# Attention softmax: the reciprocal of the row sums, as two ScalarE activations instead of a VectorE RECIPROCAL

## The chip, the cores and the metric

One Trainium2 chip, 8 cores. Each core computes one batch element (4096 tokens of width 1024) with the same program, and the cores exchange nothing. The metric is the device time of the slowest core in microseconds (us), lower is better.

## The reference, cut to what matters

```python
def ln(x): return (x - mean(x)) / sqrt(var(x) + 1e-5)          # over the last axis

def attn(x, gamma, beta, Wq, Wk, Wv, Wo):                      # 16 heads of 64
    x = ln(x) * gamma + beta
    q, k, v = heads(x @ Wq), heads(x @ Wk), heads(x @ Wv)
    scores = einsum('bhqd,bhkd->bhqk', q * s, k * s)           # s*s = 1/8
    weights = softmax(scores)
    return merge(einsum('bhqk,bhkd->bhqd', weights, v)) @ Wo

x = latents                                                    # (8, 4096, 1024)
x = x + ln(attn(ln(x), ...))
x = x + ln(ffn(ln(x), ...))                                    # token shift, sigmoid gate, relu^2
```

The division of the softmax by the sum of each row's exponentials is the part that the change touches.

## The kernel before, in words

The program is written out by hand: each operation is put into one of five queues (sync, scalar, vector, tensor, gpsimd) by `ph.op`, and `ph.wait` puts a semaphore wait into one queue. Every engine runs its queue strictly in the order in which the Python code emits it. `ph.drain` makes an engine finish what it has begun.

It has three parts: projections to q, k and v (before about 690 us in the trace), the attention (to about 3376 us), and the feed-forward part after it.

The attention runs over 8 query chunks of 512 queries (`qc`), in each over 8 pairs of heads (`pj`), and in each pair over 32 key tiles of 128 keys (`kt`). That is 64 pair iterations with the running number `idx`, and 2048 key tiles. One key tile is:

- TensorE, L782: two matmuls (one for each head) put the scores of 128 keys by 512 queries into two banks of `ps_sc`. There are two such double banks, used in turn, so that scores can run at most two tiles ahead of the exponentials.
- ScalarE, L858: one ACTIVATE takes the exponential of both heads' scores (128x1024) into `exp_sb`, which has two slots as well.
- TensorE, L848: two matmuls add the previous tile's exponentials times `v` into `ps_o`. `v` has a 65th column of ones per head, so that row 64 of `ps_o` gets the sum of the exponentials.

In TensorE's queue the scores of tile kt stand ahead of the `ps_o` matmuls of tile kt-1. The `ps_o` matmuls of the last tile (31) of a pair, here called the tail (L871), are put behind the scores of tile 0 of the next pair. At the end of a chunk the tail is emitted behind one half of an output projection (`p3a_T_ec`, L629) instead, where there is one (from the second chunk on).

After the 32 tiles VectorE waits for the tail, copies the two heads' `ps_o` (65x512) into `stage` (L885), which frees `ps_o`, and takes the reciprocal of row 64 in place, one RECIPROCAL of 1x512 for each head (L890). TensorE then spreads that row over 64 partitions by a matmul with ones (`ps_bc`, L901). It is called "pending" in the code, and is emitted at tile 8 of the next pair, but right behind the tail at the end of a chunk. VectorE multiplies `stage` by it (L910) and SyncE stores the result to HBM (L917).

From the second chunk on, the output projection and both layer norms of the previous chunk are spread over the pairs and emitted at tile 8 (`p3a_*`). Among them are small ACTIVATEs of one element per partition on ScalarE: Ln and then Exp with scale -0.5, for the reciprocal square root (L660 and L663, L697 and L700), with a drain between the two.

The lines that matter here, L880 to L896 of the kernel before:

```python
ph.wait("vector", s_mm2, mm2_chk)
...
for r2 in range(2):
    ph.op("vector", ... e.tensor_copy(stage_sb[si][0:65, :], ps_o[r2][0:65, :]), inc=s_aev)
ps_o_free_chk[idx] = s_aev.n
ph.drain("vector")
for r2 in range(2):
    ph.op("vector", ... e.reciprocal(stage_sb[si][64:65, :], stage_sb[si][64:65, :]), inc=s_rec)
rec_chk = s_rec.n
...
ph.wait("tensor", s_rec, rec_chk)     # in "pending", ahead of the ps_bc matmuls
```

These lines are emitted after all 32 tiles of a pair and ahead of tile 0 of the next.

Of the kernel before, what the change touches and what calls it, by code (L numbers as in the profile page):

```python
# [9 lines left out]
AF = mybir.ActivationFunctionType  # L10
# [43 lines left out]
def build_nc(S=4096, D=1024, H=16, dh=64):  # L54
# [25 lines left out]
    with ExitStack() as top:  # L80
        E = top.enter_context

        def sem(name):
            return Sem(E(nc.semaphore(name)))
# [32 lines left out]
        s_aev = sem("s_aev")  # L117
# [17 lines left out]
        stage_sb = [P(nc.sbuf_tensor(f"stage{i}", [128, 512], F32)) for i in range(4)]  # L135
# [19 lines left out]
        ph = Emit()  # L155
# [236 lines left out]
        for j2 in range(2 * NP):  # L392
# [12 lines left out]
                                               scale=0.5, bias=cln8_sb[:]), inc=s_s)  # L405
# [172 lines left out]
        ps_o_free_chk = {}  # L578
# [171 lines left out]
        for qc in range(QC):  # L750
# [8 lines left out]
            for pj in range(NP):  # L759
                idx = attn_iter  # L760
                pi = idx % 2
# [123 lines left out]
                          e.tensor_copy(stage_sb[si][0:65, :], ps_o[r2][0:65, :]), inc=s_aev)  # L885
                ps_o_free_chk[idx] = s_aev.n
                ph.drain("vector")
                for r2 in range(2):
                    ph.op("vector", lambda e, si=pi * 2 + r2:
                          e.reciprocal(stage_sb[si][64:65, :], stage_sb[si][64:65, :]),  # L890
                          inc=s_rec)
                rec_chk = s_rec.n

# [367 lines left out]
```

How the kernel before makes its waits and increments, by code:

```python
    def op(self, eng, fn, inc=None, k=1):  # L31
        if inc is not None:
            self.q[eng].append(lambda e, fn=fn, s=inc.h, k=k: fn(e).then_inc(s, k))
            inc.n += k
        else:
            self.q[eng].append(fn)
# [1 line left out]
    def wait(self, eng, sem, val=None):  # L38
        v = sem.n if val is None else val
        if v > 0:
            self.q[eng].append(lambda e, s=sem.h, v=v: e.wait_ge(s, v))
```

## Time and profile before

| what | us |
|---|---|
| three timed runs | 4088.42, 4232.49, 4262.14 (median 4232.49) |
| the profiled execution | 4086.56 |
| span of its slowest core (core 2), first to last instruction | 4084.8 |
| spans of the eight cores | 4068.7 to 4084.8 |
| TensorE busy, ScalarE busy, VectorE busy | 2874.4, 2470.0, 1464.4 |
| attention part, first exponential to last VectorE multiply | about 692 to 3377 |

The engines are PE (TensorE), PEld (its weight loads), ACT (ScalarE), DVE (VectorE), POOL (GpSimd) and SP (SyncE, DMA issue). A matmul that is called busy may be waiting for its turn in the array, so that PE's busy time is not its work at peak. In a timeline "x2" after an entry means two instructions in a row merged into one line, and "[1.14 <-PE ps_sc L782]" means that the engine was idle for 1.14 us before, until that operation released it. Two ACTIVATEs in a row overlap a little, so a merged pair takes less than two single ones.

### The profile page before, as it was taken

What the parts mean: (1) busy time and instruction counts of PE and PEld (TensorE: products, weight loads), DVE (VectorE), ACT (ScalarE), POOL (GpSimd) and SP (SyncE); (2) the same over time, 40 slices, a digit from 0 to 9 for tenths busy, and PEclk for the clock granted to TensorE, in tenths of its full rate; (3) what the DMA queues carried; (4) which work ended last, traced back from release to release, by engine and by line L of the source; (5) the groups of instructions that cost most, each with busy time, mean ns of one, the idle gap of its engine ahead of it and who ended that gap; (6) DMA issues with size and microseconds to landing.
All of it is one profiled execution on the core that took longest, in us unless ns stands there. A gap on an engine that the chain in (4) does not pass through costs nothing.

```text
span 4084.8 us, 40073 instructions; the slowest of 8 cores (4068.7 to 4084.8 us)
## 1 busy us (share of the span) xinstructions
PE 2874.4 (70%) x12324; PEld 878.8 (22%) x12324; DVE 1464.4 (36%) x1969; ACT 2470.0 (60%) x2643; POOL 107.7 (3%) x201
## 2 busy tenths in 40 slices
PE   0477759777777777777777777777777772367675
PEld 0133323221222122122122212212212210122232
DVE  3466653212232232333323233232322324345544
ACT  3300002887888788788788978878878880143333
POOL 1011000000000000000000000000000001000000
PEclk9999979999999999999899999999999996688887
DMA  7511123000000100100100010000010004424131
GB/s 184 144 49 46 42 45 80 3 10 20 14 21 20 37 28 16 31 25 21 33 21 24 18 37 28 16 32 24 21 38 16 25 11 105 74 68 87 52 103 62
DMA packets 173284, 176.73 MB, mean 43 GB/s; under 512 B 112656, under 2 KB 137232, under 8 KB 173088
## 3 DMA queue, kind: packets, MB, share of 16 engines
q1 hardware_dynamic: 145792, 100.71, 10.0%
q0 software_dynamic: 22688, 65.07, 5.9%
q10 hardware_dynamic: 4608, 8.39, 0.6%
q8 instruction: 116, 1.90, 0.2%
q14 instruction: 80, 0.66, 0.1%
HBM read 96.49 MB, written 67.14 MB: 40 GB/s over the span
## 4 chain that ended last, share of the span: by engine, by line
PE 43%; ACT 31%; DVE 10%; issue 9%; DMA 2%; SPq 2%; DVEq 2%; ACTq 1%; POOL 0%; POOLq 0%
ACT exp_sb L858 28%; PE ps_o L848 15%; PE ps_sc L782 9%; PE ps_sc L356 6%; PE ps_sc L509 3%; PE ps_w L629 2%; PE ps_k L1117 2%; PE ps_bcj L901 2%; DVEq L44 2%; SPq L1032 2%; PE ps_wo L1091 2%; DVE stage L890 1%; DVE sq_sb L311 1%; DMA wk_sb<-wk 1%; DVE xrT_sb L1063 1%
## 5 line engine op out<-in xcount | busy, mean ns | idle before, releaser
L858 ACT ACTIVATE exp_sb<-ps_sc,bias_cols 128x1024 bf16<-128x1024 f32 x2048 | 2180.6, 1111 | 643.1 <-PE ps_sc L782 641.2
L848 PE MATMUL ps_o<-exp_sb,v_sb 128*65 128x512 bf16 x3968 | 1190.6, 381 | 497.2 <-ACT exp_sb L858 417.4
L782 PE MATMUL ps_sc<-qtc_sb,kT_sb 64*128 64x512 bf16 x4096 | 802.8, 389 | 1.1 <-DVE v_sb L519 1.1
L885 DVE COPY stage<-ps_o 65x512 f32<-65x512 f32 x128 | 82.2, 682 | 1594.5 <-PE ps_o L871 1594.5
L848 PEld LDWEIGHTS ps_o<-exp_sb,v_sb 128*65 128x65 bf16 x3968 | 281.4, 108 | 1047.9 <-issue 1043.2
L890 DVE RECIPROCAL stage<-stage 1x512 f32<-1x512 f32 x128 | 419.5, 3315 | 5.8
L782 PEld LDWEIGHTS ps_sc<-qtc_sb,kT_sb 64*128 64x128 bf16 x4096 | 195.7, 93 | 851.9 <-issue 851.9
L1091 PE MATMUL ps_wo<-wrt_sb,xrT_sb 128*128 128x512 bf16 x512 | 130.0, 416 | 137.4 <-DVE xkT_sb L1072 86.1
L402 ACT ACTIVATE nmag_sb<-prod_sb 1x8 f32<-1x8 f32 x1 | 0.2, 208 | 371.9 <-DVE prod_sb L398 371.9
L1151 PE MATMUL ps_wo<-wvt_sb,kact_sb 128*128 128x512 bf16 x512 | 134.1, 426 | 112.7 <-DVE gg_sb L1172 100.4
L629 PE MATMUL ps_w<-wo_sb,at_sb 128*128 128x512 bf16 x512 | 141.8, 427 | 75.2 <-DVE wo_sb L637 66.0
L356 PE MATMUL ps_sc<-xat_sb,wq_sb 128*128 128x512 bf16 x512 | 123.6, 403 | 81.1 <-DMA xat_sb<-xa_h 81.1
L910 DVE TENSOR_TENSOR attnb<-stage,ps_bcj 64x512 bf16<-64x512 f32 x128 | 87.7, 685 | 170.0 <-PE ps_bcj L901 168.0
L356 PE MATMUL ps_sc<-xat_sb,wk_sb 128*128 128x512 bf16 x512 | 123.4, 403 | 0.0
L901 PE MATMUL ps_bcj<-stage,ones128f 1*64 1x512 f32 x256 | 75.9, 670 | 66.9 <-DVE stage L890 66.9
L509 PE MATMUL ps_sc<-wv_sb,xat_sb 128*128 128x512 bf16 x512 | 113.0, 384 | 4.3 <-DVE wv_sb L483 4.3
L1117 PE MATMUL ps_k<-xkT_sb,wkt_sb 128*128 128x512 bf16 x512 | 111.8, 379 | 0.0
L1091 PEld LDWEIGHTS ps_wo<-wrt_sb,xrT_sb 128*128 128x128 bf16 x512 | 52.4, 105 | 215.4 <-issue 169.5
L1184 ACT ACT_TABLE_LOAD x8 | 10.3, 1283 | 146.3 <-DVE mv L1181 146.3
L1151 PEld LDWEIGHTS ps_wo<-wvt_sb,kact_sb 128*128 128x128 bf16 x512 | 53.4, 107 | 193.4 <-issue 150.0
L1132 DVE TENSOR_TENSOR kact_sb<-k_sb 128x512 bf16<-128x512 bf16 x64 | 27.2, 425 | 171.0 <-ACT k_sb L1127 171.0
L629 PEld LDWEIGHTS ps_w<-wo_sb,at_sb 128*128 128x128 bf16 x512 | 49.9, 105 | 178.7 <-issue 142.4
(115 smaller groups left out, 1638.2 us busy)
## 6 DMA issues: line engine op xcount, KB each, us to landing
x_sb<-x SPq DMA_DIRECT2D x64, 512.0 KB, 4.9
x_h<-x1r_sb POOLq DMA_DIRECT2D x32, 512.0 KB, 2.9
x1c_sb<-x_h POOLq DMA_DIRECT2D x8, 2048.0 KB, 18.0
out<-ob_sb SPq DMA_DIRECT2D x8, 2048.0 KB, 10.6
xa_h<-xa_sb ACTq DMA_DIRECT2D x32, 256.0 KB, 4.6
qt_h<-qstage POOLq DMA_DIRECT2D x64, 128.0 KB, 2.2
qtc_sb<-qt_h SPq DMA_DIRECT2D x16, 512.0 KB, 5.0
attn_h<-attnb SPq DMA_DIRECT2D x128, 64.0 KB, 2.2
```

Source lines behind the costliest of these rows:

```text
L356: e.matmul(ps_sc[:, b * 512:(b + 1) * 512], w[:, c * D + o * 128: c * D + o * 128 + 128], xat_sb[:, (pxt * CT + c) * 512:(pxt * CT + c + 1 ...
L509: e.matmul(ps_sc[:, b * 512:(b + 1) * 512], xat_sb[:, (pxt * CT + c) * 512 + it * 128: (pxt * CT + c) * 512 + it * 128 + 128], wv_sb[:, c ...
L629: e.matmul(ps_w3[:], at3_sb[:, c * 512 + it * 128: c * 512 + it * 128 + 128], wo_sb[:, c * D + ec * 512: c * D + ec * 512 + 512], start=st ...
L782: e.matmul(ps_sc[:, (bp + r2) * 512:(bp + r2 + 1) * 512], kT_sb[lo:lo + 64, pj * S + kt * 128: pj * S + (kt + 1) * 128], qtc_sb[lo:lo + 64 ...
L848: e.matmul(ps_o[r2][0:65, :], v_sb[:, (kt - 1) * HW + hh * 65: (kt - 1) * HW + hh * 65 + 65], exp_sb[:, (bpo + r2) * 512:(bpo + r2 + 1) * ...
L858: e.activation(exp_sb[:, bp * 512:(bp + 2) * 512], ps_sc[:, bp * 512:(bp + 2) * 512], AF.Exp, bias=bias_cols[:, pj:pj + 1], scale=0.125),
L890: e.reciprocal(stage_sb[si][64:65, :], stage_sb[si][64:65, :]),
L901: e.matmul(ps_bc[r2], ones128f[64:65, :], stage_sb[si][64:65, :], start=True, stop=True, tile_position=(64, 64 * r2)), inc=s_bct)
L910: e.tensor_tensor(attnb_sb[si][:], stage_sb[si][0:64, :], ps_bc[r2], ALU.mult), inc=s_amu)
L1091: e.matmul(ps_wo[ppw][:, ec * 512:(ec + 1) * 512], xrT_sb[:, (pp * CT + c) * 512 + it * 128: (pp * CT + c) * 512 + it * 128 + 128], wrt_sb ...
L1117: e.matmul(ps_k3[ppk][:], wkt_sb[:, c * D + o * 128: c * D + o * 128 + 128], xkT_sb[:, (pp * CT + c) * 512:(pp * CT + c + 1) * 512], start ...
L1151: e.matmul(ps_wo[ppw][:, ec * 512:(ec + 1) * 512], kact_sb[:, c * 512 + it * 128: c * 512 + it * 128 + 128], wvt_sb[:, c * D + ec * 512: c ...
```

## The change

The two RECIPROCALs of a pair leave VectorE's queue. ScalarE's queue gets, behind the 32nd exponential of the pair and ahead of the first of the next, a wait for both copies into `stage`, Ln of row 64 for both heads, a drain, and Exp with scale -1 of the same row for both heads, since 1/s = exp(-ln s). The second pair of ACTIVATEs raises the semaphore `s_rec` that the RECIPROCALs raised. Nothing else is changed. The lines behind it move down by six (the ps_bc matmuls are L907 and the multiply L916).

```diff
                 ps_o_free_chk[idx] = s_aev.n
                 ph.drain("vector")
+                ph.wait("scalar", s_aev, ps_o_free_chk[idx])
                 for r2 in range(2):
-                    ph.op("vector", lambda e, si=pi * 2 + r2:
-                          e.reciprocal(stage_sb[si][64:65, :], stage_sb[si][64:65, :]),
+                    ph.op("scalar", lambda e, si=pi * 2 + r2:
+                          e.activation(stage_sb[si][64:65, :], stage_sb[si][64:65, :], AF.Ln))
+                ph.drain("scalar")
+                for r2 in range(2):
+                    ph.op("scalar", lambda e, si=pi * 2 + r2:
+                          e.activation(stage_sb[si][64:65, :], stage_sb[si][64:65, :], AF.Exp,
+                                       scale=-1.0),
                           inc=s_rec)
                 rec_chk = s_rec.n
```

ScalarE's queue at the start of the attention, with the semaphores that each instruction waits for (`s_sct` is raised by the scores, `s_mm2` by the tail, `s_aev` by the copies, `s_v` by other work of VectorE). First the kernel before:

```order
L858 ACTIVATE exp_sb<-ps_sc,bias_cols 128x1024 [waits s_sct,s_v]
L858 ACTIVATE exp_sb<-ps_sc,bias_cols 128x1024 [waits s_sct] x31
L858 ACTIVATE exp_sb<-ps_sc,bias_cols 128x1024 [waits s_sct,s_v]
L858 ACTIVATE exp_sb<-ps_sc,bias_cols 128x1024 [waits s_sct,s_mm2]
L858 ACTIVATE exp_sb<-ps_sc,bias_cols 128x1024 [waits s_sct] x30
```

The same place in the changed kernel:

```order
L858 ACTIVATE exp_sb<-ps_sc,bias_cols 128x1024 [waits s_sct,s_v]
L858 ACTIVATE exp_sb<-ps_sc,bias_cols 128x1024 [waits s_sct] x31
L891 ACTIVATE stage<-stage 1x512 [waits s_aev]
L891 ACTIVATE stage<-stage 1x512
L895 ACTIVATE stage<-stage 1x512 x2
L858 ACTIVATE exp_sb<-ps_sc,bias_cols 128x1024 [waits s_sct,s_v]
L858 ACTIVATE exp_sb<-ps_sc,bias_cols 128x1024 [waits s_sct,s_mm2]
L858 ACTIVATE exp_sb<-ps_sc,bias_cols 128x1024 [waits s_sct] x30
```

Four ACTIVATEs and one wait now stand between the last exponential of each pair and the first of the next, 64 times.

VectorE's queue at the same place, two pairs of the first chunk, before:

```order
 L885 COPY stage<-ps_o 65x512 x2
-L890 RECIPROCAL stage<-stage 1x512 x2
-L910 TENSOR_TENSOR attnb<-stage,ps_bcj 64x512 x2
-L885 COPY stage<-ps_o 65x512 x2
-L890 RECIPROCAL stage<-stage 1x512 x2
-L910 TENSOR_TENSOR attnb<-stage,ps_bcj 64x512 x2
```

In the changed kernel the rows of L890 are gone from it, and copies and multiplies follow each other. TensorE's queue and the two DMA queues hold the same instructions in the same order as before.

## Rows read from the trace of the kernel before

**Rows 1.** The page: head, and the chain that ended last, by line

```profile
span 4084.8 us, 40073 instructions; the slowest of 8 cores (4068.7 to 4084.8 us)
...
ACT exp_sb L858 28%; PE ps_o L848 15%; PE ps_sc L782 9%; PE ps_sc L356 6%; PE ps_sc L509 3%; PE ps_w L629 2%; PE ps_k L1117 2%; PE ps_bcj L901 2%; DVEq L44 2%; SPq L1032 2%; PE ps_wo L1091 2%; DVE stage L890 1%; DVE sq_sb L311 1%; DMA wk_sb<-wk 1%; DVE xrT_sb L1063 1%
```

**Rows 2.** Groups by line: instruction, count, busy us, mean ns, idle before it

```profile
L858 ACT ACTIVATE exp_sb<-ps_sc,bias_cols 128x1024 bf16<-128x1024 f32 x2048 | 2180.6, 1111 | 643.1 <-PE ps_sc L782 641.2 <-issue 0.4
...
L1127 ACT ACTIVATE k_sb<-ps_k 128x512 bf16<-128x512 f32 x64 | 38.2, 597 | 69.0 <-PE ps_k L1117 69.0
...
L1184 ACT ACT_TABLE_LOAD x8 | 10.3, 1283 | 146.3 <-DVE mv L1181 146.3
...
L663 ACT ACTIVATE rs<-rs 128x1 f32<-128x1 f32 x32 | 6.5, 203 | 2.2
...
L890 DVE RECIPROCAL stage<-stage 1x512 f32<-1x512 f32 x128 | 419.5, 3315 | 5.8
```

**Rows 3.** Timeline, ScalarE around the change of pairs at 1850 us

```profile
1849.49 2.18 ACT L858 ACTIVATE exp_sb<-ps_sc,bias_cols 128x1024 bf16<-128x1024 f32 x2 [0.15 <-PE ps_sc L782]
1851.82 1.11 ACT L858 ACTIVATE exp_sb<-ps_sc,bias_cols 128x1024 bf16<-128x1024 f32 x1 [0.15 <-PE ps_sc L782]
1854.07 2.12 ACT L858 ACTIVATE exp_sb<-ps_sc,bias_cols 128x1024 bf16<-128x1024 f32 x2 [1.14 <-PE ps_sc L782]
...
1860.64 0.28 ACT L660 ACTIVATE rs<-mv,ceps_sb 128x1 f32<-128x1 f32 x1
1860.99 0.20 ACT L663 ACTIVATE rs<-rs 128x1 f32<-128x1 f32 x1
1861.10 1.10 ACT L858 ACTIVATE exp_sb<-ps_sc,bias_cols 128x1024 bf16<-128x1024 f32 x1
```

**Rows 4.** The same change of pairs: VectorE's copies, and TensorE

```profile
1850.75 0.59 PE L871 MATMUL ps_o<-exp_sb,v_sb 128*65 128x512 bf16 x2 [0.35 <-ACT exp_sb L858]
...
1851.28 0.39 PE L782 MATMUL ps_sc<-qtc_sb,kT_sb 64*128 64x512 bf16 x2
...
1851.52 1.28 DVE L885 COPY stage<-ps_o 65x512 f32<-65x512 f32 x2 [25.27 <-PE ps_o L871]
...
1853.06 0.59 PE L848 MATMUL ps_o<-exp_sb,v_sb 128*65 128x512 bf16 x2 [1.39 <-ACT exp_sb L858]
```

**Rows 5.** Timeline, ScalarE behind a chunk's end, at 1351 us

```profile
1350.78 2.12 ACT L858 ACTIVATE exp_sb<-ps_sc,bias_cols 128x1024 bf16<-128x1024 f32 x2 [18.39 <-PE ps_sc L782]
...
1360.09 2.10 ACT L858 ACTIVATE exp_sb<-ps_sc,bias_cols 128x1024 bf16<-128x1024 f32 x2
```

**Rows 6.** Timeline, the end of the first chunk, at 1000 to 1021 us

```profile
1000.61 6.55 DVE L890 RECIPROCAL stage<-stage 1x512 f32<-1x512 f32 x2
...
1007.42 1.97 PE L901 MATMUL ps_bcj<-stage,ones128f 1*64 1x512 f32 x4 [8.36 <-DVE stage L890]
...
1010.37 2.12 ACT L858 ACTIVATE exp_sb<-ps_sc,bias_cols 128x1024 bf16<-128x1024 f32 x2 [12.04 <-PE ps_sc L782]
...
1013.30 1.11 ACT L858 ACTIVATE exp_sb<-ps_sc,bias_cols 128x1024 bf16<-128x1024 f32 x1 [0.81 <-PE ps_sc L782]
...
1020.72 2.12 ACT L858 ACTIVATE exp_sb<-ps_sc,bias_cols 128x1024 bf16<-128x1024 f32 x2 [0.15 <-PE ps_sc L782]
```

**Rows 7.** Stretches: us, busy of PE, PEld, DVE, ACT, POOL, PEclk, DMA share, GB/s

```profile
807.60:810.90 3.30, 3.30 (x10) 0.58 (x8) 3.30 (x2) 1.57 (x2) 0.00 (x0) 0.50 0.00 0
...
1007.40:1015.70 8.30, 7.01 (x20) 1.26 (x20) 1.37 (x2) 4.10 (x4) 0.00 (x0) 0.50 0.31 93
...
692.00:3376.00 2684.00, 2059.80 (x8888) 541.06 (x8884) 785.21 (x680) 2196.29 (x2156) 33.86 (x63) 0.98 0.08 23
```

**Rows 8.** Waits: who waited for whom, us, times, longest

```profile
PE ps_bcj L901 <- DVE stage L890: 66.9, 8, 8.4
```

**Rows 9.** Timeline, ScalarE behind VectorE's small result, at 3384 us

```profile
3384.10 0.21 DVE L653 BATCH_NORM_AGGREGATE mv<-st 128x2 f32<-128x12 f32 x1
...
3384.41 0.29 ACT L660 ACTIVATE rs<-mv,ceps_sb 128x1 f32<-128x1 f32 x1 [20.25 <-DVE mv L653]
```

## The prediction

> **What bounds the kernel now.** I read the page first. Its chain of what ended last goes 28% through the exponentials of L858 and 24% through the matmuls L848 and L782, and only 1% through a line that handles the row sums, L890 [rows 1]. So the attention stage, 2684 of the 4084.8 us of the span [rows 1, 7], is what counts. Next the groups by line: 2048 exponentials take 2180.6 us and ScalarE idles 643.1 us ahead of them, nearly all for scores. The 128 RECIPROCALs take 3315 ns each, 419.5 us in all [rows 2]. That is a large sum, but on VectorE, which is busy for 785 us of the 2684 [rows 7]. Then the timeline. Within a pair of heads the exponentials come two by two, 2.12 us for a pair, with 0.15 us of waiting [rows 3]: ScalarE is busy for 2.12 of each 2.27 us and is the pace-setter, while TensorE follows. Any time that ScalarE spends between two exponentials is therefore time of the kernel, unless an idle stretch nearby gives it back.
>
> Who waits for the reciprocals? The waits answer: TensorE's `ps_bc` matmuls wait for L890 in 8 places, 66.9 us together [rows 8]. These are the 8 ends of a query chunk, where `ps_bc` stands right behind the tail. At the other 56 changes of pairs `ps_bc` is emitted eight tiles later, and no wait for L890 is listed there. So the RECIPROCALs are hidden 56 times and on the path 8 times.
>
> **What the change removes.** At a chunk's end the first RECIPROCAL starts at 1000.61 and the `ps_bc` matmuls start at 1007.42, 6.81 us later, of which 6.55 are the two RECIPROCALs and 0.26 the handing over [rows 6]. In their place come two Ln, a drain and two Exp. No row shows a 1x512 ACTIVATE. The nearest is L1127, 512 elements per partition, 597 ns. The ends are L663 with one element, 203 ns, and L858 with 1024, 1111 ns [rows 2]. I take 597, which has the right length. Two ACTIVATEs in a row overlap by 0.10 us (2 x 1.111 - 2.12), so a pair takes 1.09, and the drain between Ln and Exp leaves 0.07 us (from 1860.64 + 0.28 = 1860.92 to 1860.99) [rows 3]. Together 1.09 + 0.07 + 1.09 = 2.25 us, and 0.26 for the handing over: 2.51 instead of 6.81. I book -4.30 us x 8 = -34 us. Behind it VectorE's multiply, the second half of the projection and the scores follow as before, each waiting for the one ahead, so the gain should come through in full.
>
> **What the change adds, at the 56 other changes of pairs.** The wait for the copies stands in ScalarE's queue behind exponential 31 and ahead of exponential 0 of the next pair, and all that queue stands behind it. Today exponential 31 (the first of the two at 1849.49) ends at 1850.60 and exponential 0 has begun 0.04 us before that, since its scores were ready [rows 3]. With the change it comes in this order:
>
> 1. From the end of exponential 31 the tail matmuls start at 1850.75, the copies run from 1851.52 to 1852.80 [rows 4]: 2.20 us.
> 2. VectorE's result reaches ScalarE after 0.10 us (3384.31 to 3384.41) [rows 9].
> 3. Ln, Ln, drain, Exp, Exp: 2.25 us as above, less 0.10 of overlap with the next exponential.
>
> Exponential 0 so starts 2.20 + 0.10 + 2.15 = 4.45 us after the end of exponential 31, 4.49 us later than today.
>
> Some of this comes back. Today ScalarE idles 1.14 us ahead of exponential 2, since TensorE may not begin the new `ps_o` until the copies have freed it: it starts at 1853.06, 0.26 us behind the end of the copies [rows 3, 4]. With the change the copies are long done by then, as behind a chunk's end. From exponential 0 to exponential 8 is 10.54 us in the first case (1850.56 to 1861.10) [rows 3] and 9.31 us in the second (1350.78 to 1360.09) [rows 5]. That gives back 1.23 us, and nothing further: two double banks of scores are all that TensorE can run ahead, and once ScalarE is at its pace of 0.15 us idle in a pair, there is nothing left to catch up with. Net 3.26 us x 56 = +183 us.
>
> **What it does to TensorE's clock.** In the new gap TensorE has issued the scores of tiles 0 and 1 and then waits for exponential 0: today it stops at about 1851.67 and starts at 1853.06, 1.39 us [rows 4]; then it would start about 1850.60 + 4.45 + 1.11 + 0.1 = 1856.3, after 4.6 us without work. At the first chunk's end, after 8.36 us without work, the granted clock is 0.50, its 1.2 GHz level, until 1015.70 [rows 6, 7], and exponential 0 to 8 takes 10.35 us (1010.37 to 1020.72) instead of 9.31, so a slow start costs 1.04 us. A shorter gap can do it too: just behind the change of pairs at 805 us the clock is 0.50 for 3.3 us [rows 7]. So I take it that 4.6 us lowers the clock nearly every time: 1.04 x 56 = +58 us. A part of it is paid today already. A mean clock of 0.98 in 2684 us is 107 us at half clock; the chunk ends with some 10 us each make 80 of them, the other 27 are 8 stretches like the one at 807.60 [rows 7]: -8 us. The Trainium skill (TensorE: Matmul & The Clock Gate, "HAM oscillation") says that a TensorE which waits between bursts is throttled again and starts each burst cold; this trace shows it at the chunk ends, and by that rule the change pays at all 56 places.
>
> **The sum.** +183 + 58 - 8 - 34 = +199 us. From the profiled execution's 4086.56 us that is 4286 us, 4.9% more. The profiled execution lies at the low end of the runs shown (4088.42 to 4262.14, median 4232.49); on the median the same addition would give 4431. What VectorE saves, 419.5 us, counts for nothing beyond the 34: it idles for 25.27 us before each copy [rows 4], so the copies start no earlier. `ps_bc` at tile 8 waits for `s_rec` some 10 us after it is raised, and the stores and their DMAs move with the multiplies.
>
> The unknown price is that of one 1x512 ACTIVATE, four of them at all 64 places. At 203 ns the sum falls by 0.394 x 4 x 64 = 101 us, to 4185; at 1111 ns it rises by 0.514 x 256 = 132 us, to 4418.
>
> **The rivals.**
>
> - *The clock stays up.* 4.6 us may be too short, where 8.36 was long enough. For it speaks that most of today's gaps of 1.39 us do not lower the clock (0.98 over the stage) [rows 7]; against it that some do, with a third of the new gap. Then the 58 - 8 us fall away: 4236 us. Chance 0.12.
> - *The clock costs twice as much.* The slow stretch may last past exponential 8, or come again at tile 8 beside `ps_bc`. Another 1.04 x 56: 4344 us. Chance 0.13.
> - *Table loads.* Ln and Exp could each need a load of ScalarE's tables. A load takes 1283 ns in the feed-forward part, where sigmoid and Ln alternate [rows 2]; two for each of 64 pairs would add 164 us: 4450 us. Against it: L660 (Ln), L663 (Exp) and L858 follow each other within 0.1 us with no load between them [rows 3]. Chance 0.05. The Trainium skill (ScalarE: Activation LUTs, "What ACT_TABLE_LOAD costs") puts a switch with its drain at 2.66 us, which would make it 340 us by an estimate from that page; the same page lists one set that holds both functions, and the rows agree.
> - *Not slower.* ScalarE idles 643 us ahead of its exponentials [rows 2]. If the path at the 56 places ran through TensorE and not through ScalarE, the added 4.49 us would fill idle time that is there anyway, and only the gain at the 8 chunk ends would be left: 4086.56 - 34 = 4053 us. It decides from the point at which more than 3.9 of the 4.49 us are taken up (34 / 56 = 0.6 may be left over). The idle time within a pair speaks for it: 16 waits of 0.15 us are 2.4 us. Against it stands that each of these is the time from one exponential's end through four matmuls to the next, so it doesn't shrink when ScalarE is late, and all that has been seen to come back is 1.23 us. Chance 0.03.
>
> **How the numbers follow.** The forecast has 0.65, the rivals 0.12, 0.13, 0.05 and 0.03, and 0.02 is for something unseen. The predicted time is 4286 us. The low end, 4200, lies below the case without the clock and near that of the cheapest ACTIVATE; the high end, 4440, takes in the doubled clock cost and the dearest ACTIVATE, and also the case that the changed kernel's time is taken where today's median lies (4431). About 2% is what a measurement of this kernel can tell from no change, that is 85 us. To stay within it, the net cost at each of the 56 places would have to be under 2.1 us instead of the 4.2 that I sum up. That leaves 0.03 for the same, 0.01 for faster and 0.96 for slower.
>
> **What would show it.** In the changed kernel's profile: two groups of 128 ACTIVATEs of 1x512 at some 0.6 us each and no table loads before 3400 us; ScalarE waits of about 2.3 us for VectorE's copies, once for each pair; TensorE's longest common wait in front of L848 at 4.6 us instead of 1.39; more stretches at clock 0.50 in the attention, and a mean under 0.98; idle time before the `ps_bc` matmuls at the chunk ends down from 8.36 to about 4.1 us; VectorE's busy time down by 420 us. The forecast is wrong if exponential 0 starts much sooner than 4.4 us after exponential 31, if the distance to exponential 8 is not between 9.3 and 10.4 us, or if the chunk ends shrink by other than 4.3 us.

## The result and the profile after

| | before | after |
|---|---|---|
| median of 10 timed runs each | 4090.45 | 4372.38 |
| profiled execution | 4086.56 | 4324.62 |
| span of its slowest core | 4084.8 | 4322.9 |
| ratio | | 1.0583, 95% interval 1.0569 to 1.0596 |

Executions in which the cores of a die run at a lower clock than they otherwise do are left out of every ratio below, and of the rows of a profiled execution that was one of them only the cores of the other die are used; they came up in 2 of the 10 runs before and in 5 of the 10 after, which is why the medians lie further apart than the ratio says. The change costs 238 us (4322.9 - 4084.8). Forecast were 199 us, 4286, in the range of 4200 to 4440.

The page of the kernel after: busy times, and its groups of instructions that answer to [rows 2] and [rows 8] (busy us, mean ns, idle before).

```profile
span 4322.9 us, 40235 instructions; the slowest of 8 cores (4305.7 to 4322.9 us)
...
PE 2970.5 (69%) x12230; PEld 888.9 (21%) x12324; DVE 1044.7 (24%) x1841; ACT 2623.9 (61%) x2899; POOL 107.8 (2%) x201
...
L858 ACT ACTIVATE exp_sb<-ps_sc,bias_cols 128x1024 bf16<-128x1024 f32 x2048 | 2188.1, 1111 | 577.6 <-PE ps_sc L782 571.2
L848 PE MATMUL ps_o<-exp_sb,v_sb 128*65 128x512 bf16 x3968 | 1270.4, 403 | 658.3 <-ACT exp_sb L858 584.7
...
L891 ACT ACTIVATE stage<-stage 1x512 f32<-1x512 f32 x128 | 73.1, 617 | 152.9 <-DVE stage L885 152.9
...
L907 PE MATMUL ps_bcj<-stage,ones128f 1*64 1x512 f32 x256 | 75.8, 669 | 33.6 <-ACT stage L895 33.6
```

VectorE's busy time fell by 420 us, just what the RECIPROCALs took, and the kernel is slower: a busy time that goes away is worth nothing by itself. ScalarE has 128 ACTIVATEs at L891 (and as many at L895) of 617 ns, and waits 152.9 us for the copies, 2.39 us for each pair. The wait of `ps_bc` at the chunk ends went from 66.9 [rows 8] to 33.6 us. L848 is the other row to look at. Of the kernel before it reads:

```profile
L848 PE MATMUL ps_o<-exp_sb,v_sb 128*65 128x512 bf16 x3968 | 1190.6, 381 | 497.2 <-ACT exp_sb L858 417.4
```

Its mean went from 381 ns to 403, and its wait for exponentials from 417 to 585 us. The first is the clock (the experiments below show it), the second the new gap.

An inner change of pairs after the change, ScalarE, against [rows 3]:

```profile
1859.80 1.12 ACT L858 ACTIVATE exp_sb<-ps_sc,bias_cols 128x1024 bf16<-128x1024 f32 x1 [0.16 <-PE ps_sc L782]
1863.21 1.14 ACT L891 ACTIVATE stage<-stage 1x512 f32<-1x512 f32 x2 [2.29 <-DVE stage L885]
1864.42 1.14 ACT L895 ACTIVATE stage<-stage 1x512 f32<-1x512 f32 x2
1865.59 2.12 ACT L858 ACTIVATE exp_sb<-ps_sc,bias_cols 128x1024 bf16<-128x1024 f32 x2
1868.52 1.12 ACT L858 ACTIVATE exp_sb<-ps_sc,bias_cols 128x1024 bf16<-128x1024 f32 x1 [0.82 <-PE ps_sc L782]
1870.06 1.11 ACT L858 ACTIVATE exp_sb<-ps_sc,bias_cols 128x1024 bf16<-128x1024 f32 x1 [0.42 <-PE ps_sc L782]
1871.59 2.12 ACT L858 ACTIVATE exp_sb<-ps_sc,bias_cols 128x1024 bf16<-128x1024 f32 x2 [0.42 <-PE ps_sc L782]
```

TensorE at the same place, against [rows 4], and the stretch behind it (us, busy of PE, PEld, DVE, ACT, POOL, PEclk, DMA, GB/s):

```profile
1861.59 0.39 PE L782 MATMUL ps_sc<-qtc_sb,kT_sb 64*128 64x512 bf16 x2
1866.84 1.03 PE L848 MATMUL ps_o<-exp_sb,v_sb 128*65 128x512 bf16 x2 [4.87 <-ACT exp_sb L858]
1867.81 0.60 PE L782 MATMUL ps_sc<-qtc_sb,kT_sb 64*128 64x512 bf16 x2
```

```profile
1866.80:1871.40 4.60, 4.56 (x12) 0.87 (x12) 0.00 (x0) 3.14 (x3) 0.00 (x0) 0.50 0.00 0
```

Read it from the top: exponential 31 ends at 1860.92, 2.29 us go by until the copies' result is there, the four ACTIVATEs take until 1865.56, and exponential 0 starts at 1865.59, 4.67 us behind exponential 31. TensorE had nothing to do for 4.87 us, and then runs 4.6 us at a granted clock of 0.50, the lower of its two levels (1.2 GHz): two `ps_o` matmuls take 1.03 us instead of 0.59. ScalarE sees that as waits of 0.82 and 0.42 us, where a fast TensorE makes it wait 0.15 for each two exponentials.

The starts of the 2048 exponentials give the same for all places. These four numbers are used for every run below, in us, all means on one core (the eight cores of a run differ by 0.1 to 0.2 us in "0 to 8" and "8 to 31"):

- pause: from the end of exponential 31 to the start of exponential 0, 56 inner changes of pairs
- 0 to 8: from the start of exponential 0 to that of exponential 8, the same 56
- ends: the same as pause at the chunk ends, from the second on
- time: of the whole execution that was profiled

| kernel | pause | 0 to 8 | ends | time |
|---|---|---|---|---|
| before | -0.01 | 10.61 | 18.2 | 4086.6 |
| after | 4.67 | 10.82 | 14.3 | 4324.6 |

4.68 + 0.21 = 4.89 us at 56 places are 274 us. Tiles 8 to 31 got 0.16 us shorter (28.55 to 28.39), -9. The eight chunk ends give -28 by the experiment with these alone, and -32 by the rows. That is 233 to 237 of the 238.

### The profile page after: what moved, and what is told of

Its sections match the earlier page's. It is cut to its first block, busy times and chain, and to the rows that moved or that the text cites. A ratio compares the mean times of both kernels' runs of the same rounds, so it can differ in the third digit from the quotient of the medians.

```text
span 4322.9 us, 40235 instructions; the slowest of 8 cores (4305.7 to 4322.9 us)
## 1 busy us (share of the span) xinstructions
PE 2970.5 (69%) x12230; PEld 888.9 (21%) x12324; DVE 1044.7 (24%) x1841; ACT 2623.9 (61%) x2899; POOL 107.8 (2%) x201
## 4 chain that ended last, share of the span: by engine, by line
PE 44%; ACT 30%; DVE 9%; issue 9%; DVEq 3%; DMA 2%; SPq 2%; ACTq 2%; POOL 0%; POOLq 0%
ACT exp_sb L858 25%; PE ps_o L848 17%; PE ps_sc L782 9%; PE ps_sc L356 6%; PE ps_sc L509 3%; DVEq L44 2%; PE ps_w L629 2%; PE ps_k L1123 2%; SPq L1038 2%; PE ps_bcj L907 2%; PE ps_wo L1097 1%; ACT stage L895 1%; ACTq L44 1%; DVE sq_sb L311 1%; DMA wk_sb<-wk 1%
## 5 line engine op out<-in xcount | busy, mean ns | idle before, releaser
L848 PE MATMUL ps_o<-exp_sb,v_sb 128*65 128x512 bf16 x3968 | 1270.4, 403 | 658.3 <-ACT exp_sb L858 584.7
L782 PE MATMUL ps_sc<-qtc_sb,kT_sb 64*128 64x512 bf16 x4096 | 837.2, 406 | 1.1 <-DVE v_sb L519 1.1
L848 PEld LDWEIGHTS ps_o<-exp_sb,v_sb 128*65 128x65 bf16 x3968 | 290.8, 112 | 1237.6 <-issue 1233.0
L916 DVE TENSOR_TENSOR attnb<-stage,ps_bcj 64x512 bf16<-64x512 f32 x128 | 87.7, 685 | 824.6 <-PE ps_bcj L907 822.6
L891 ACT ACTIVATE stage<-stage 1x512 f32<-1x512 f32 x128 | 73.1, 617 | 152.9 <-DVE stage L885 152.9
L907 PE MATMUL ps_bcj<-stage,ones128f 1*64 1x512 f32 x256 | 75.8, 669 | 33.6 <-ACT stage L895 33.6
L356 PEld LDWEIGHTS ps_sc<-xat_sb,wq_sb 128*128 128x128 bf16 x512 | 51.2, 103 | 152.7 <-issue 101.7
```

Source lines behind the costliest of these rows:

```text
L356: e.matmul(ps_sc[:, b * 512:(b + 1) * 512], w[:, c * D + o * 128: c * D + o * 128 + 128], xat_sb[:, (pxt * CT + c) * 512:(pxt * CT + c + 1 ...
L782: e.matmul(ps_sc[:, (bp + r2) * 512:(bp + r2 + 1) * 512], kT_sb[lo:lo + 64, pj * S + kt * 128: pj * S + (kt + 1) * 128], qtc_sb[lo:lo + 64 ...
L848: e.matmul(ps_o[r2][0:65, :], v_sb[:, (kt - 1) * HW + hh * 65: (kt - 1) * HW + hh * 65 + 65], exp_sb[:, (bpo + r2) * 512:(bpo + r2 + 1) * ...
L907: e.matmul(ps_bc[r2], ones128f[64:65, :], stage_sb[si][64:65, :], start=True, stop=True, tile_position=(64, 64 * r2)), inc=s_bct)
L916: e.tensor_tensor(attnb_sb[si][:], stage_sb[si][0:64, :], ps_bc[r2], ALU.mult), inc=s_amu)
```

## The experiments

**The wait alone and the work alone.** One kernel keeps the RECIPROCALs on VectorE and adds only the wait, the other adds only four ACTIVATEs on spare rows of `stage` (set to 1 at the start, not shown), with no wait. Both do it at all 64 places.

```diff
                 ps_o_free_chk[idx] = s_aev.n
                 ph.drain("vector")
+                ph.wait("scalar", s_aev, ps_o_free_chk[idx])
```

```diff
                 ph.drain("vector")
+                for r2 in range(2):
+                    ph.op("scalar", lambda e, r2=r2:
+                          e.activation(stage_sb[r2][96:97, :], stage_sb[r2][96:97, :], AF.Ln))
+                ph.drain("scalar")
+                for r2 in range(2):
+                    ph.op("scalar", lambda e, r2=r2:
+                          e.activation(stage_sb[r2][96:97, :], stage_sb[r2][96:97, :], AF.Exp,
+                                       scale=-1.0))
```

> The kernel before, with the added wait of ScalarE for both copies, but the reciprocals still on VectorE. Theory (the added cost is the time that ScalarE's queue stands still between exponential 31 and exponential 0, less what comes back ahead of exponential 2, plus what the idle TensorE loses in clock): exponential 0 starts 2.3 us after the end of exponential 31 instead of -0.01; the 1.2 us ahead of exponential 2 come back, and the clock takes between 0 and 1.5 us, so +1.1 to +2.6 us at each of 56 places, 4150 to 4235 us, with about 4190 in the middle. The chunk ends stay at 18.3 us (12.0 for the first). Rival (a wait without work is free, since ScalarE would stand still ahead of exponential 2 anyway): under 4110 us.

> The kernel before, with two Ln, a drain and two Exp of 1x512 on spare rows of stage between exponential 31 and exponential 0, without a wait; the real reciprocals stay on VectorE, so the result doesn't use these four. The wait alone cost +129 us (exponential 0 2.41 us after exponential 31, exponential 0 to 8 at 10.5 us). Theory (what counts is the length of ScalarE's pause, whatever fills it): the pause is 2 x 1.14 + 0.07 = 2.35 us less an overlap, the same as with the wait, so 4195 to 4220 us. The two alone then add up to about 258 us, and the change, which has both at the inner places, shows 271 there: additive, since each pays part of the clock. Rival (work on ScalarE costs more or less than an equal wait, for instance since the wait hides VectorE's copies and the work doesn't): outside 4180 to 4235 us.

| kernel | pause | 0 to 8 | ends | time |
|---|---|---|---|---|
| wait alone | 2.41 | 10.5 | 18.6 | 4220.6 |
| work alone | 2.40 | 10.45 | 18.6 | 4213.2 |

ScalarE in each of the two kernels, at an inner change of pairs (the first row of each is exponential 31):

```profile
1858.44 1.11 ACT L858 ACTIVATE exp_sb<-ps_sc,bias_cols 128x1024 bf16<-128x1024 f32 x1 [0.16 <-PE ps_sc L782]
1861.96 2.12 ACT L858 ACTIVATE exp_sb<-ps_sc,bias_cols 128x1024 bf16<-128x1024 f32 x2 [2.40 <-DVE stage L885]
```

```profile
1859.10 1.11 ACT L860 ACTIVATE exp_sb<-ps_sc,bias_cols 128x1024 bf16<-128x1024 f32 x1 [0.16 <-PE ps_sc L784]
1860.24 1.14 ACT L892 ACTIVATE stage<-stage 1x512 f32<-1x512 f32 x2
1861.45 1.14 ACT L896 ACTIVATE stage<-stage 1x512 f32<-1x512 f32 x2
1862.61 2.12 ACT L860 ACTIVATE exp_sb<-ps_sc,bias_cols 128x1024 bf16<-128x1024 f32 x2
```

Against the profiled execution of before the wait costs 134 us and the work 127. (The ratio of the work alone is 1.034, interval 1.027 to 1.041; the wait alone has none. Three of its six runs lie within 2 us of 4221.) The rows of the two are nearly the same: 2.41 and 2.40, 10.5 and 10.45. So a pause of 2.4 us costs the same whether ScalarE waits in it or works in it, though only one of them does anything for the result. "A wait alone is free" is out.

The expectation above has the two add up to the inner places of the whole change (258 against 271). Before I had the result of the wait I had expected the opposite: that they fall short by one payback of 1.2 us a place, some 67 us. They fall short by much less: 134 + 127 = 261 against 265, or 245 against 265 by the three rows at the 56 places. This is not because the parts are independent. In each kernel alone "0 to 8" is 10.5: about 1.3 us come back and about 1.2 us are lost to the clock, so that a pause of 2.4 us costs little more or less than its own length. The whole change gets the 1.3 back once and loses 1.5 to the clock (10.82). That the sums lie so close is in part luck.

**Filling the gap of TensorE.** If the loss in "0 to 8" is the clock, matmuls whose results nobody uses must bring it back. They are put behind the scores of tile 1 at the 56 inner places, first 16, then 22 of them, and write to the `ps_bc` bank while it is free.

```diff
+                        if kt == 1 and idx >= 1 and pj != 0:
+                            ph.wait("tensor", s_amu, 2 * (idx - 1))
+                            for _f in range(22):
+                                ph.op("tensor", lambda e, pj=pj:
+                                      e.matmul(ps_bcj[:, :],
+                                               kT_sb[0:64, pj * S: pj * S + 128],
+                                               qtc_sb[0:64, pj * 512:(pj + 1) * 512],
+                                               start=True, stop=True))
                         if kt == 1 and idx >= 1:
                             ph.wait("tensor", s_aev, ps_o_free_chk[idx - 1])
```

> The changed kernel, with 16 more matmuls (64x128 by 64x512, results unused, written to the ps_bc bank while it is free) in TensorE's queue behind the scores of tile 1, at the 56 inner changes of pairs: 16 x 0.213 = 3.4 us of work in a gap of 4.87 us. Theory (exponential 0 to 8 takes 10.82 us instead of 9.3 because the clock is at 0.50 after the gap): it comes back to 9.3 to 9.6 us, the mean clock of the attention from 0.92 to 0.97 or more, and the time to 4240 to 4260 us. Rival (the 1.5 us come from something else, such as the new place of the ACTIVATEs): 10.8 us and about 4325 us, or more where the added matmuls delay the next ones.

> The changed kernel with 22 instead of 16 added matmuls in TensorE's gap, 22 x 0.216 = 4.75 of 4.87 us, so that hardly any idle time is left. With 16 the gap kept 1.42 us and a stretch at clock 0.50 still followed most of them, exponential 0 to 8 at 10.1 us. Theory (all of the 1.5 us over 9.3 is clock): 9.3 us at nearly every place, 56 x 0.8 = -45 us against the run with 16, 4235 to 4250 us. Rival (the stretches at 0.50 come from something else than idle time): 10.1 us and 4280 us or more.

| kernel | gap left | pause | 0 to 8 | mean clock, 692 to 3500 us | time |
|---|---|---|---|---|---|
| after | 4.87 | 4.67 | 10.82 | 0.92 | 4324.6 |
| 16 matmuls | 1.42 | 4.68 | 10.05 | 0.96 | 4288.0 |
| 22 matmuls | about 0.1 | 4.68 | 9.28 | 0.99 | ratio 1.0391 (1.0367 to 1.0416) |

TensorE in the kernel with 16, at an inner change of pairs:

```profile
1848.07 3.61 PE L844 MATMUL ps_bcj<-qtc_sb,kT_sb 64*128 64x512 bf16 x16
1853.10 0.59 PE L856 MATMUL ps_o<-exp_sb,v_sb 128*65 128x512 bf16 x2 [1.42 <-ACT exp_sb L866]
1853.62 0.39 PE L782 MATMUL ps_sc<-qtc_sb,kT_sb 64*128 64x512 bf16 x2
1854.11 0.81 PE L856 MATMUL ps_o<-exp_sb,v_sb 128*65 128x512 bf16 x2
1854.84 0.61 PE L782 MATMUL ps_sc<-qtc_sb,kT_sb 64*128 64x512 bf16 x2
```

With 22, on core 2:

```profile
1836.73 4.91 PE L844 MATMUL ps_bcj<-qtc_sb,kT_sb 64*128 64x512 bf16 x22
1841.76 0.59 PE L856 MATMUL ps_o<-exp_sb,v_sb 128*65 128x512 bf16 x2
```

The same stretch of 2808 us in the kernel after, with 16 and with 22 matmuls:

```profile
692.00:3500.00 2808.00, 2081.78 (x8523) 531.29 (x8550) 354.74 (x536) 2257.84 (x2317) 32.81 (x61) 0.92 0.07 22
```

```profile
692.00:3500.00 2808.00, 2250.84 (x9548) 611.93 (x9548) 358.42 (x542) 2283.16 (x2345) 32.77 (x61) 0.96 0.07 22
```

```profile
692.00:3500.00 2808.00, 2295.45 (x10023) 646.09 (x10021) 364.45 (x551) 2308.84 (x2381) 33.30 (x62) 0.99 0.08 22
```

With 16 the expectation was missed: 37 us came back (4324.6 - 4288.0) instead of 65 to 85. The remaining 1.42 us are as long as the gap of the kernel before, and behind most of them the clock still fell (at 36 to 46 of the 56 places, by core), in the rows above one us into the burst. With 22 "0 to 8" is 9.28, as behind a chunk's end [rows 5]: all that could come back. On the ratio the change costs 160 us then, against 238: **the clock costs the changed kernel 78 us**, give or take 11 by the two intervals, and the pause at full clock is the rest. The rows say the same: (10.82 - 9.28 - 0.16) x 56 = 77. Some 7 of them the kernel before pays too, since 7 of its 56 places have a stretch at clock 0.50 and take 11.53 us instead of 10.48 (core 0). The kernel with 22 does 1232 matmuls more than the changed one and is faster.

**The ACTIVATEs later in the queue.** At the 56 inner places the wait and the four ACTIVATEs are put behind exponential 4 of the next pair, in another kernel behind exponential 1, and in a third behind 4 with TensorE's two gaps filled by 5 and 11 matmuls as above. At the chunk ends they stay in place.

```diff
+                def mk_act(pi=pi, chk=ps_o_free_chk[idx]):
+                    def emit():
+                        ph.wait("scalar", s_aev, chk)
...
+                    return emit
+                if pj == NP - 1:
+                    mk_act()()
+                else:
+                    act_q[0] = mk_act()
+                rec_chk = 2 * (idx + 1)
```

```diff
                     chk_kt[kt] = s_exp.n
+                    if kt == 4 and act_q[0] is not None:
+                        act_q[0]()
+                        act_q[0] = None
```

> The changed kernel, but at the 56 inner changes of pairs the wait, the Ln and the Exp are emitted in ScalarE's queue behind exponential 4 of the next pair, when the copies are long done; at the chunk ends as in the change. Theory (ScalarE is the pace-setter, so its work costs in full wherever it stands, only the wait and the clock loss go): 2.3 us x 56 = +129, chunk ends -28 to -34, so 4180 to 4195 us; exponential 0 follows 31 at once again. Rival (work that nobody waits for fits into ScalarE's idle 0.15 us and the like): 4050 to 4100 us.

> The kernel with the ACTIVATEs behind exponential 4 (measured 4337 us, where 4187 was expected from work alone), with 5 added matmuls behind the scores of tile 1 and 11 behind the scores of tile 6 at the 56 inner places, so that TensorE's two gaps of 1.39 and 2.60 us are nearly filled. Theory (the missing 150 us are the clock: two gaps close together bring it to 0.50 for 7 to 10 us, which takes in the slow ps_bc and projection matmuls of tile 8): most of it comes back, 4180 to 4215 us. Rival (the late place costs in another way, by the order of the pairs of exponentials or a wait): 4290 us or more.

> As the kernel with the late ACTIVATEs, but behind exponential 1 instead of 4, where ScalarE idles 1.14 us anyway and the copies are just done. Theory: 2.31 us of work less 1.0 us of that idle time, one single gap of TensorE of about 2.5 us behind the scores of tile 3 instead of two apart; 56 x 1.3 = 73 for work and 56 x 0 to 1.5 for the clock, -30 at the chunk ends: 4130 to 4215 us, less than the kernel with the wait alone at the 56 places. Rival (the idle 1.14 us is not to be had, since the gap is made by the copies and ScalarE's work then only pushes the next gap out): as late as with tile 4, 4300 us or more.

| kernel | pause | 0 to 8 | 8 to 31 | time |
|---|---|---|---|---|
| before | -0.01 | 10.61 | 28.55 | 4086.6 |
| behind 4 | 0.07 | 13.3 | 30.8 | 4344.3 |
| behind 4, gaps filled | -0.02 | 13.0 | 28.3 | 4176.3, ratio 1.0215 (1.0195 to 1.0235) |
| behind 1 | -0.01 | 12.4 | 28.6 | 4162.8, ratio 1.0161 (1.0141 to 1.0181) |

Behind 4 was the worst miss of an expectation: 4180 to 4195 was expected, with the wait and the clock loss gone, and it is slower than the change itself. TensorE in that kernel shows why:

```profile
1876.49 0.59 PE L849 MATMUL ps_o<-exp_sb,v_sb 128*65 128x512 bf16 x2 [2.60 <-ACT exp_sb L859]
1877.02 0.61 PE L783 MATMUL ps_sc<-qtc_sb,kT_sb 64*128 64x512 bf16 x2
1877.55 1.06 PE L849 MATMUL ps_o<-exp_sb,v_sb 128*65 128x512 bf16 x2
1878.55 0.61 PE L783 MATMUL ps_sc<-qtc_sb,kT_sb 64*128 64x512 bf16 x2
1879.09 1.97 PE L918 MATMUL ps_bcj<-stage,ones128f 1*64 1x512 f32 x4
1880.98 1.06 PE L849 MATMUL ps_o<-exp_sb,v_sb 128*65 128x512 bf16 x2
```

The four ACTIVATEs open a second gap of 2.60 us some 8 us behind the first (which ends at 1868.43 in this pair, 1.39 us), and the clock is low from 1877 to 1887, where `ps_bc` stands too (1.97 us instead of 1.07). Tiles 8 to 31 so take 30.8 us, against 28.3 with the gaps filled. The projections at tile 8 are not what makes it dear: pairs with them lose no more (34.0 against 31.3 us) than pairs without (29.3 against 26.4). Filling both gaps brings back 168 us, a little more than the 150 that I missed. So at this place the 2.4 us of work cost 2.4 us (13.0 against 10.61), and the rest of the loss was the clock.

Behind exponential 1 the work falls into idle time that exists. ScalarE there:

```profile
1841.23 2.18 ACT L859 ACTIVATE exp_sb<-ps_sc,bias_cols 128x1024 bf16<-128x1024 f32 x2 [0.15 <-PE ps_sc L783]
1843.56 1.12 ACT L859 ACTIVATE exp_sb<-ps_sc,bias_cols 128x1024 bf16<-128x1024 f32 x1 [0.15 <-PE ps_sc L783]
1844.70 1.15 ACT L897 ACTIVATE stage<-stage 1x512 f32<-1x512 f32 x2
1845.92 1.15 ACT L901 ACTIVATE stage<-stage 1x512 f32<-1x512 f32 x2
1847.09 2.12 ACT L859 ACTIVATE exp_sb<-ps_sc,bias_cols 128x1024 bf16<-128x1024 f32 x2
```

Exponential 1 ends at 1844.68 and exponential 2 starts 2.41 us later, where 1.14 us is the gap of before [rows 3]: half of the work is hidden. Over the 56 places it is the same: where no stretch at clock 0.50 follows (23 of them, core 1), "0 to 8" is 11.76, against 10.48 at such places before, 1.3 us more for 2.4 us of work. The other 33 places take 12.78. With the same four ACTIVATEs per pair this kernel is 162 us faster than the change (4324.6 - 4162.8), by the place of the wait and the ACTIVATEs in the queue alone. It is still slower than the kernel before, where the same work on VectorE is hidden.

**The chunk ends alone.** The change is made in the last pair of each chunk only. In a second kernel, whose edit is shown against the first, the Ln there reads `ps_o` directly, so it needs no copy first.

```diff
+                if pj == NP - 1:
+                    ph.wait("scalar", s_aev, ps_o_free_chk[idx])
...
+                else:
+                    for r2 in range(2):
+                        ph.op("vector", lambda e, si=pi * 2 + r2:
+                              e.reciprocal(stage_sb[si][64:65, :], stage_sb[si][64:65, :]),
+                              inc=s_rec)
```

```diff
+                nrow = 64 if pj == NP - 1 else 65
                 for r2 in range(2):
...
-                          e.tensor_copy(stage_sb[si][0:65, :], ps_o[r2][0:65, :]), inc=s_aev)
+                          e.tensor_copy(stage_sb[si][0:nrow, :], ps_o[r2][0:nrow, :]), inc=s_aev)
...
-                    ph.wait("scalar", s_aev, ps_o_free_chk[idx])
+                    ph.wait("scalar", s_mm2, mm2_chk)
...
-                              e.activation(stage_sb[si][64:65, :], stage_sb[si][64:65, :], AF.Ln))
+                              e.activation(stage_sb[si][64:65, :], ps_o[r2][64:65, :], AF.Ln))
```

> The kernel before, with the change made only in the last pair of each chunk (8 of 64), where TensorE waits for the reciprocals at once. Theory: ScalarE idles there anyway; the wait of ps_bc falls from 8.4 to 4.2 us, and the exponentials of the next chunk start 3.9 us (first chunk 4.1 us) sooner, 8 x 4 = -32 us: 4054 to 4062 us against 4090. Rival (the gain is taken up by the next wait, such as the loads or the projection's copy): above 4080 us.

> As the run with the change at the chunk ends alone, but there the Ln reads row 64 of ps_o directly and waits for the tail instead of for the copies, and the copies take 64 rows instead of 65. Theory: the Ln starts 1.3 to 1.4 us sooner, 8 x 1.35 = -11 us more: 4043 to 4051 us. Rival (ps_bc waits for nothing else, but the copies and the Ln read the same banks of ps_o at once and slow each other, or the multiply waits for something else): no less than the run with the chunk ends alone.

| kernel | ratio to before | 95% interval | ends | spans of cores 4 to 7 |
|---|---|---|---|---|
| chunk ends | 0.9932 | 0.9889 to 0.9975 | 14.3 | 4040.8 to 4056.4 |
| chunk ends from PSUM | 0.9904 | 0.9868 to 0.9941 | 12.2 | 4029.2 to 4042.4 |

Before, the spans of cores 4 to 7 were 4068.7 to 4083.7. TensorE at the end of the second chunk in each:

```profile
1335.78 1.97 PE L913 MATMUL ps_bcj<-stage,ones128f 1*64 1x512 f32 x4 [4.16 <-ACT stage L896]
```

```profile
1328.02 1.07 PE L914 MATMUL ps_bcj<-stage,ones128f 1*64 1x512 f32 x4 [2.62 <-ACT stage L897]
```

8.36 us [rows 6] became 4.16 and 2.62. Both intervals lie below 1, so both kernels beat the one before as well as the change. The first came out as expected (4054 to 4062; its lowest runs are 4053.7 and 4057.8). The second did not reach its 4043 to 4051: its lowest runs are 4051.4 and 4051.7. The wait went down by 1.5 us eight times, 12 us, as expected, and the spans of cores 4 to 7 by about as much, but the two intervals overlap, and the two lowest runs of each lie only 2 and 6 us apart. That the second is better than the first is likely, and by how much is open. This is what was good in the change, without what it cost: 28 to 39 us less than before.

## Why the prediction was right, and where it was off

The forecast, slower by 199 us, had the right direction, places and mechanism; 238 us came. Step by step, in us:

| step | forecast | measured | shown by |
|---|---|---|---|
| chunk ends | -34 | -28 (interval -45 to -10) | the kernel with these alone, 0.9932 |
| pause at full clock, per place | 4.49 - 1.23 = 3.26 | 4.69 - 1.33 = 3.36 | 22 matmuls in the gap |
| the same x 56 | +183 | +188 | |
| clock | +58 - 8 = +50 | +78 | 22 matmuls in the gap, 238 - 160 |
| sum | +199 | +238 | |

The 1.33 holds the clock loss that the kernel before has already, 0.13 us a place. Like for like with the forecast, which took that loss as the -8 in its clock term, the pause is +195 and the clock +71. All three terms were off in the same direction, so no error hid another.

- **That the RECIPROCALs are hidden at the 56 inner places**: `ps_bc` waits for them only 8 times [rows 8]. The two kernels that keep them and add only the wait or only the work cost 261 us together (245 by the rows), and the inner places of the change, which has taken them off VectorE, cost 265: no gain from taking them away is to be seen. And the kernel with the chunk ends alone, which keeps them at the inner places, has all of the gain.
- **The copies' wait** of 2.30 us was 2.29. **The four ACTIVATEs** were put at 2.15 up to exponential 0 and took 2.38: one takes 617 ns instead of the 597 of L1127, and the overlap of 0.10 us with the next exponential isn't there (it starts 0.03 us after the end of L895). This is the 0.22 us by which 4.67 is longer than 4.45.
- **What comes back** was put at 1.23 and is 1.33 (10.61 to 9.28), or 1.20 without the clock loss of before (10.48 to 9.28).
- **The clock** is the term that was mis-sized. "0 to 8" in place of 9.31 was put at 10.35, from the start of the second chunk, and is 10.82: 1.5 us a place instead of 1.04. By the prediction's own signs this one was wrong, since the distance to exponential 8 was to lie between 9.3 and 10.4 us. Why the inner places are dearer than the one that I took the price from is not shown. There `ps_bc` and the first scores ran at the low clock ahead of exponential 0, where no exponential waited for them. But what was left of the slow stretch behind exponential 0 was nearly as long: 5.4 us at clock 0.50 (a mean of 0.74 over the 10.35 us), against 5.9 us on the mean of the 56 inner places (core 0). The 14 of these with less than 5.2 us take 10.44, the 26 with more than 6.4 us take 11.06. By these, my estimate is that the half microsecond more explains 0.2 of the 0.5 us; the rest is open.
- **The chunk ends** gave 3.9 us each instead of 4.3, the same 0.2 in the ACTIVATEs among it. "Other than 4.3" was a sign of being wrong as well, a small one.

Of the rivals, "the clock stays up" is out: filling the gap with work brought 78 us. "The clock costs twice as much" (4344) was nearer to 4324.6 in its number than the forecast (4286), but not in its mechanism: the slow stretch ended ahead of exponential 8, and tiles 8 to 31 took 28.39 us, less than before. No table was loaded in the attention: ScalarE's table loads are the same as before, one at L264 ahead of it and 16 in the feed-forward part. The Trainium skill (ScalarE: Activation LUTs, "Table sets: the hidden batching unit") lists one set that has both Exp and Ln. The trace agrees, with no load among the 2048 exponentials and the 256 ACTIVATEs. "Not slower" is out: a pause of 2.4 us costs 127 to 134 us, and the most that was ever taken up is the idle time ahead of exponential 2.

What stays open: what makes the clock fall or not behind a gap of 1.4 us. In the kernel before it falls at 2 to 9 of the 56 places, by core, and costs 1.05 us there (11.53 against 10.48). Behind the 1.42 us that 16 matmuls leave it falls at 36 to 46. And the rows, 274 - 9 - 32 = 233, leave 5 us of the 238 without a place.

## What to carry to other kernels

Before work is moved from a slow engine to a fast one, ask which of them is waited for: two RECIPROCALs of 3.3 us that end before anyone needs them are cheaper than four ACTIVATEs of 0.6 us in the queue of the engine that sets the pace. A wait in a strictly ordered queue is paid by all that stands behind it, here as dearly as work of the same length, so the position in the queue is a parameter of its own (behind exponential 1 instead of ahead of exponential 0: 162 us). And a pause of the pace-setter is paid a second time by a TensorE that comes back from it at half clock, here 78 us in all; look at the mean time of the matmul groups (381 to 403 ns) and at the clock behind the gaps, and apply a change only where its wait is really the one that ends last, here 8 places of 64.

## What the runs showed of the hardware that I had not expected

- Matmuls that compute nothing used made the changed kernel 78 us faster, 22 of them in each gap of 4.87 us.
- Two gaps of 1.39 and 2.60 us, 8 us apart, cost more clock (168 us by filling them) than one of 4.87 us (78 us). In the trace the clock is at 0.50 for 8.2 us a pair instead of 6.5, and the float32 matmuls of tile 8 run in it. How much of the loss is theirs was not tested.
- ACTIVATEs of 1x512 on one partition, SBUF to SBUF, overlap by 0.09 us with each other (a pair takes 1.14 us, one 0.617) but not with the large exponentials ahead of and behind them (0.02 to 0.03 us of distance), while the 128x1 ones do overlap with these [rows 3]. With the source in PSUM (the kernel whose Ln reads `ps_o`) a pair took 1.07 us.
